# A convolution scan with a fused normalisation: readings planned for both chains, normalising split anew, one VectorE order for all steps

**Trace summary.** How to read it: one execution, slowest core, us unless ns; L and a number is a source line. 1 busy time by engine, 2 the same in 40 slices (tenths; PEclk the granted TensorE clock), 3 DMA queues, 4 the chain that set the end, 5 groups by cost and what they waited for, 6 DMA issues and landing times.

```text
span 2218.8 us, 31771 instructions
## 1 busy us (share of the span) xinstructions
PE 2046.3 (92%) x10066; PEld 1713.2 (77%) x10066; DVE 1944.5 (88%) x3864; ACT 1653.2 (75%) x3080; POOL 560.7 (25%) x341
## 2 busy tenths in 40 slices
PE   2887889999998999999998999999999999998887
PEld 0776777887886788888787778888887887887877
DVE  7887879999997999999897899989989999988997
ACT  6888887678888888568888888758888655644543
POOL 0222222222222222222222222222222222222222
PEclk7998999999999999999999999999999999999999
DMA  9575544445565656236555655425654423423221
GB/s 381 165 226 189 193 140 167 131 133 178 175 201 167 206 171 224 102 112 200 178 178 175 214 178 187 147 89 162 198 180 161 156 89 112 134 67 112 90 90 67
DMA packets 218565, 356.53 MB, mean 161 GB/s; under 512 B 5280, under 2 KB 201888, under 8 KB 218400
## 3 DMA queue, kind: packets, MB, share of 16 engines
q1 hardware_dynamic: 218400, 354.51, 49.1%
HBM read 236.52 MB, written 117.96 MB: 160 GB/s over the span
## 4 chain that ended last, share of the span: by engine, by line
PE 56%; DVE 24%; ACT 10%; issue 9%; DVEq 0%; DMA 0%; POOLq 0%; POOL 0%; ACTq 0%
PE y_ps L375 34%; PE minus_ps L375 11%; PE one_ps L375 10%; DVE z L714 6%; ACT xn L481 6%; DVE e L724 3%; DVE z L726 2%; ACT positive L509 2%; DVE ends L744 2%; DVE part L686 2%; DVE y_ps L700 1%; DVE e L737 1%; DVE part L685 1%; DVE y_ps L690 1%; DVE y_ps L692 1%
## 5 line engine op out<-in xcount | busy, mean ns | idle before, releaser
L365 POOL TENSOR_TENSOR xr<-positive,xr 128x800 f32<-128x800 f32 (+1 forms) x334 | 559.2, 1674 | 1652.0 <-DVE middle L730 1287.6
L375 PE MATMUL y_ps<-ends,w 128*128 128x264 f32 (+1 forms) x4008 | 804.2, 355 | 28.7 <-DVE ends L744 28.7
L375 PEld LDWEIGHTS y_ps<-ends,w 128*128 128x128 f32 x4008 | 669.8, 188 | 144.9 <-issue 44.9
L481 ACT ACTIVATE xn<-xr,norm 128x102 f32<-128x102 f32 x1528 | 767.3, 587 | 1.4 <-DVE norm L673 1.4
L375 PE MATMUL y_ps<-e,w 128*128 128x272 f32 (+1 forms) x2004 | 466.5, 369 | 72.5 <-ACT positive L506 47.7
L375 PE MATMUL minus_ps<-middle,w 128*128 128x272 f32 (+1 forms) x2004 | 458.9, 365 | 20.6 <-DVE part L686 17.4
L375 PE MATMUL one_ps<-middle,w 128*128 128x272 f32 (+1 forms) x2004 | 464.1, 368 | 0.0
L375 PEld LDWEIGHTS y_ps<-e,w 128*128 128x128 f32 x2004 | 348.2, 192 | 149.1 <-issue 56.4
L714 DVE SCALAR_TENSOR_TENSOR z<-y_ps,xn 128x864 f32<-128x864 f32 (+1 forms) x326 | 303.0, 930 | 136.8 <-PE y_ps L375 75.3
L375 PEld LDWEIGHTS minus_ps<-middle,w 128*128 128x128 f32 x2004 | 348.9, 191 | 87.2 <-DVE part L686 28.4
L506 ACT ACTIVATE positive<-y_ps 128x272 f32<-128x272 f32 (+1 forms) x334 | 163.1, 488 | 321.1 <-DVE z L714 297.2
(11 more groups left out here) (66 smaller groups left out, 694.3 us busy)
## 6 DMA issues: line engine op xcount, KB each, us to landing
xr<-in_x SPq DMA_DIRECT2D x96, 1200.0 KB, 8.9
out<-xr SPq DMA_DIRECT2D x96, 1200.0 KB, 6.3
stat_in<-in_x SPq DMA_DIRECT2D x124, 900.0 KB, 5.1
xr<-in_x SPq DMA_DIRECT2D x4, 900.0 KB, 10.9
xr<-in_taps SPq DMA_DIRECT2D x1, 576.0 KB, 13.5
bias_col<-in_bias SPq DMA_DIRECT2D x1, 0.5 KB, 14.7
```

Source lines behind the costliest of these rows:

```text
L365: nc.gpsimd.tensor_tensor(x_row(c, n, lo, hi), positive[lane][:, lo:hi, :], x_row(c, n, lo, hi), ALU.add).then_inc(row_final[lane], 1)
L375: return nc.tensor.matmul(bank, weight, moving, start=start, stop=stop, skip_group_check=True)
L481: last = nc.scalar.activation(rows_n, rows, ACT.Identity, scale=norm[c][:, g % 2, 0, b:b + 1], bias=norm[c][:, g % 2, 1, b:b + 1])
```

**Old kernel.**

| what | value |
|---|---|
| median of 3 runs | 2223.5 us (2222.58 to 2224.07) |
| profiled execution, time and span | 2220.57 us, 2218.8 us |
| PE, DVE, ACT busy over the span | 92%, 88%, 75% |
| mean granted TensorE clock | 0.984 of full speed |
| 150 to 210 us (half steps of chain 0): PE, DVE, ACT busy | 47.11, 46.65, 53.47 us of 60 |
| 560 to 620 us (full steps): PE, DVE, ACT busy | 59.28, 54.70, 52.56 us of 60 |
| 680 to 740 us (full steps): PE, DVE, ACT busy | 53.71, 47.05, 52.19 us of 60 |
| 2000 to 2100 us (half steps of chain 1): PE, DVE, ACT busy | 85.28, 88.75, 49.79 us of 100 |
| VectorE idle, by what ended it: L714 by PE products, L714 by ACT `xn`, L685 by ACT `plus_one`, L685 by PE `minus_ps` | 75.3, 56.6, 34.6, 21.9 us |

**Computes.**

```python
def gn(v, G=32, eps=1e-5):               # mean and variance over 4 channels x 36 x 100
    ...
    return ((g - m) / jnp.sqrt(s + eps)).reshape(v.shape)

def step(carry, x_row):                  # x_row: 64 x 128 x 100
    inp = x_row + carry
    out = relu(conv_row(inp) + bias)     # 9 taps, 128 -> 128 channels, padding 4
    return out, out

out = x + scan(step, zeros, rows_of(gn(x)))
```

**Modification.** Three things are changed. The half images read in each step come from a plan (`readings`) made for both chains, with at most two readings (a sum or a sum of squares) in a step and three in steps 23 to 28; before, each chain read one half image at each of its rows 13 to 28, and where both chains did so, one step held two half images. The eight images of a chunk are normalised in parts of 3, 2 and 3 for chain 0's later chunks (3, 3 and 2 elsewhere), and each part is split into images that come before lane 0's positive part and images that come after it. Half steps use the order of VectorE's work that full steps already had.

```diff
--- before.py
+++ after.py
@@ -35,7 +35,6 @@
     CHUNKS = H // R
     ALL_CHUNKS = GROUPS * CHUNKS
     XS, NS = 3, 2
-    NORM_AT = ((0, 3), (3, 6), (6, 8))
 
 
 
@@ -46,13 +45,12 @@
     BN = 2 * PIECES * 6
 
 
-    TAKES = range(13, 13 + 2 * G)
     AGGREGATE, MEANS, VARIANCES, SCALES = 29, 30, 31, 32
 
 
 
     LANES = (0, 1)
-    LEAD = H - TAKES[0]
+    LEAD = 23
     STEPS = ROWS + LEAD
     MIDDLE = G // 2
     HALVES = ((0, MIDDLE), (MIDDLE, G))
@@ -84,9 +82,31 @@
         g, r = divmod(step - LEAD * c, H)
         return (g, r) if g + 1 < GROUPS else None
 
-    def taken_in(c, step):
-        at = before_next_group(c, step)
-        return (at[0] + 1, at[1] - TAKES[0]) if at and at[1] in TAKES else None
+
+
+
+    readings = {step: [] for step in range(STEPS)}
+
+    def read_from(c, g, first, late=STEPS):
+        step = first
+        for j in range(2 * G):
+            for squares in (False, True):
+                if len(readings[step]) == (3 if step >= late else 2):
+                    step += 1
+                readings[step].append((c, g, j, squares))
+
+    read_from(1, 0, 0)
+    read_from(0, 1, 2 * G, late=LEAD)
+    for g in range(2, GROUPS):
+        read_from(0, g, H * (g - 1) + AGGREGATE - 2 * G)
+    for g in range(1, GROUPS):
+        read_from(1, g, H * (g - 1) + AGGREGATE + 4)
+
+
+    def norm_parts(c, k):
+        if c or R * k <= LEAD:
+            return ((0, 3), (3, 6), (6, 8))
+        return ((0, 3), (3, 5), (5, 8))
 
     x_view = x.rearrange("b c h w -> c b (h w)")
     out_view = out.rearrange("b c h w -> c b (h w)")
@@ -319,10 +339,10 @@
             for slot in range(SLOTS, FIRST_SLOTS):
                 sp.wait_ge(stat_taken[slot], uses[slot])
             for step in range(STEPS):
+                for c, g, j, squares in readings[step]:
+                    if squares and j + 2 < 2 * G:
+                        load_half(c, g, j + 2)
                 for c in CHAINS:
-                    taken = taken_in(c, step)
-                    if taken and taken[1] + 2 < 2 * G:
-                        load_half(c, taken[0], taken[1] + 2)
                     at = before_next_group(c, step)
                     if at and at[1] == AGGREGATE and at[0] + 2 < GROUPS:
                         for j in range(2):
@@ -544,10 +564,25 @@
                 act.wait_ge(var_eps[c], g + 1)
                 nc.scalar.activation(stat[c][:, 3, :], stat[c][:, 2, :], ACT.Sqrt).then_inc(root_ready[c], 1)
 
-            def normalise_next(c, step):
-                k, part = divmod(step - LEAD * c, R)
-                if -1 <= k < ALL_CHUNKS - 1:
-                    normalise(c, k + 1, *NORM_AT[part])
+            def read(c, g, j, squares):
+                if squares:
+                    take_square_sum(c, g, j)
+                else:
+                    take_sum(c, g, j)
+
+
+            def normalised_in(c, step):
+                k, at = divmod(step - LEAD * c, R)
+                if not -1 <= k < ALL_CHUNKS - 1:
+                    return None
+                first, end = norm_parts(c, k + 1)[at]
+                if step >= ROWS or c == 0 and (step >= LEAD or at == R - 1):
+                    split = end
+                elif c == 0 or at == R - 1 and step >= LEAD:
+                    split = end - 1
+                else:
+                    split = first
+                return k + 1, first, split, end
 
             act.wait_ge(warmed, 1)
             nc.scalar.activation(warm[:, 0:1], warm[:, 0:1], ACT.Sqrt)
@@ -564,30 +599,26 @@
             act.wait_ge(weights_loaded, 32)
 
             for step in range(STEPS):
-                halves = [(c,) + taken_in(c, step) for c in CHAINS if taken_in(c, step)]
-                alone = step < LEAD or step >= ROWS
                 take_one(0, step)
                 for c in CHAINS:
                     at = before_next_group(c, step)
                     if at and at[1] == SCALES:
                         roots(c, at[0] + 1)
-                if halves:
-                    take_sum(*halves[0])
+                for reading in readings[step][:1]:
+                    read(*reading)
                 take_one(1, step)
-                if halves:
-                    take_square_sum(*halves[0])
-
-                early = [c for c in CHAINS if not alone and c == 0
-                         or (step + 1 - LEAD * c) % R == 0 and step + 1 < STEPS and work(0, step + 1)[0] == c]
-                for c in early:
-                    normalise_next(c, step)
+                for reading in readings[step][1:2]:
+                    read(*reading)
+                parts = [(c, normalised_in(c, step)) for c in CHAINS if normalised_in(c, step)]
+                for c, (k, first, split, end) in parts:
+                    if first < split:
+                        normalise(c, k, first, split)
                 positive_part(0, step)
-                for half in halves[1:]:
-                    take_sum(*half)
-                    take_square_sum(*half)
-                for c in CHAINS:
-                    if c not in early:
-                        normalise_next(c, step)
+                for c, (k, first, split, end) in parts:
+                    if split < end:
+                        normalise(c, k, split, end)
+                for reading in readings[step][2:]:
+                    read(*reading)
                 positive_part(1, step)
 
         @block.vector
@@ -808,24 +839,14 @@
                 middle_streams(lane, 0)
 
             for step in range(STEPS):
-                if LEAD <= step < ROWS:
-                    outer_outputs(0, step)
-                    last_difference(0, step)
-                    inner_outputs(0, step)
-                    last_difference(1, step)
-                    end_streams(0, step)
-                    end_streams(1, step)
-                    outer_outputs(1, step)
-                    inner_outputs(1, step)
-                else:
-                    last_difference(0, step)
-                    last_difference(1, step)
-                    end_streams(0, step)
-                    end_streams(1, step)
-                    outer_outputs(0, step)
-                    inner_outputs(0, step)
-                    outer_outputs(1, step)
-                    inner_outputs(1, step)
+                outer_outputs(0, step)
+                last_difference(0, step)
+                inner_outputs(0, step)
+                last_difference(1, step)
+                end_streams(0, step)
+                end_streams(1, step)
+                outer_outputs(1, step)
+                inner_outputs(1, step)
                 for c in CHAINS:
                     small_statistics(c, step)
                 if step + 1 < STEPS:
```

**Forecast.** VectorE was taken to bound the half steps, with ScalarE nearly full in the first section, and TensorE the 121 full steps. 26 + 12 + 19 + 19 = 76 us, less 4, gave 2,152 us, between 2,122 and 2,182.

**Effect.** The kernel now needs 4.0% less time.

| | before | after |
|---|---|---|
| median | 2223.04 us (4 runs) | 2135.23 us (4 runs, 2133.62 to 2135.41) |
| ratio, 95% interval | | 0.9604 (0.9587 to 0.962) |
| profiled execution, time and span | 2220.57, 2218.8 us | 2135.41, 2133.7 us |
| PE, DVE, ACT busy, us | 2046.3, 1944.5, 1653.2 | 2025.9, 1906.4, 1651.7 |
| mean granted TensorE clock | 0.984 | 0.991 |

A forecast was written before the change was run, and what follows sets the result against it.

The forecast's parts named there:

- Readings of both chains in one step: Four steps with overlapped readings took 68.5 us where 55.4 is usual; this goes, twice: 26 us.
- First section: First 23 half steps: readings at 13 to 15 and late normalising go, 20 us; steps 23 to 28 return 8: 12.
- Normalising in full steps: Full steps: VectorE's 0.94 us wait every third step goes; per three steps 0.3 us with readings, 1.0 without: 19 us.
- Last section: Last 23 steps: VectorE's outputs before end streams remove PE wait and GpSimd overlap; 8.83 to about 8.0 us, 19 us.
- 4 us less for new collisions: Whole kernel: 4 us taken off the summed gain of 76 us for new collisions.
- The way to end slower: ScalarE, full in steps 23 to 28, delays every third row 1 us more; half steps gain nothing: 2,232 us.

**Why the prediction was right, and where its sizes were off.**

The forecast was 2,152 us, between 2,122 and 2,182, faster; measured were 2135.23 us, 87.8 us less than before and 16.8 us under the forecast. (ScalarE's "positive part" below reads a row's result out of a PSUM bank; a "reading" is one of its passes over a half image for the statistics; a "lane" is one of the two rows worked in a step.) The main cause is that work of ScalarE no longer stands where TensorE and VectorE wait for what comes after it: the new split of normalising, made alone on the kernel before, took 36.2 us off (2221.59 to 2185.36 us), the new plan of readings alone 31.1 us (2222.0 to 2190.90 us). VectorE's new order alone took 13.8 us (2222.0 to 2208.18 us). By section of the run, 29.8 us came from the first 22 half steps, 27.0 us from two groups of four full steps, 21.1 us from the last 23 half steps and 12.5 us from the other full steps; steps 23 to 28 gave back 5.5 us. That the time fell so near the forecast is in part luck: the first section and the last gave 14 us more than forecast, the other full steps 6.5 us less.

**Readings of both chains in one step: 26 us forecast, right.** The four steps took 68.5 and 69.4 us and take 55.4 us each time, 27.0 us together. With the new plan of readings alone, those eight steps became 25.1 us shorter and the kernel took 2190.90 us.

**First section: 12 us forecast, 24.3 measured (29.8 less 5.5 given back). This is the term that was mis-sized.** The forecast took ScalarE as nearly full there and put 20 us on the readings of steps 13 to 15 and the late normalising together, less 8 given back. The readings were the smaller share: their plan alone gave 10.2 us and cost 5.7 in the next six steps. What was priced too low is the place of normalising. Three images of a chain, at one step even six in one row (5.84 us), stood between the positive parts of the two lanes, and TensorE may not begin the second lane's products before its positive part has been read out of PSUM. TensorE waited 0.88 us for it in two steps of three, 3.75 us behind the six images, and twice 4.40 us where two readings stood there with three images; with the plan of readings alone each of these two is 0.88 us or none. Moving some images ahead, with nothing else changed, took 16.3 us off this section: most waits of 0.88 us went, and those of 4.40 and 3.75 us became 2.69 us at most. The forecast named how busy ScalarE was (53.47 of 60 us) and no wait of TensorE for it, while the order of the same work set how long the others waited. VectorE's new order gave 3.3 us there alone and 6.6 us beside the other two parts; the forecast counted nothing for it. The three parts alone sum to 29.8 us there (16.3, 10.2 and 3.3), just what they gave together, but since the order is worth more in company, this sum does not show that they are independent.

**Normalising in full steps: 19 us forecast, 12.5 measured.** The mechanism was right: lane 1's wait of 0.94 us goes, but chain 0's last part of three images makes lane 0's input row wait 1.62 us while readings go on. The forecast counted 0.3 us gained in three such steps; it is 0.1 us (14.6 to 14.5). Without readings it is the 1.0 us forecast. With parts of 3, 3 and 2 images and all else as in the change, the long step only moved to the step before (14.3 to 14.4 us), and the kernel took 2129.32 us: with four images ahead of lane 0's positive part lane 1's row waits again, 0.65 us. In steps with readings the extra image cost time in both places that were tried.

**Last section: 19 us forecast, 21.1 measured, 8.83 to 7.92 us a step where 8.0 was forecast.** The cause named, that VectorE's end streams run beside GpSimd's addition, was shown: with VectorE's order kept and only GpSimd's addition put after the end streams, two of them took 0.82 us instead of 1.65, the section became 13.7 us shorter and the kernel took 2200.47 us. But the forecast gave the whole gain to VectorE's order, and that step was wrong: with the new order alone the section became only 9.3 us shorter, since in two steps of three ScalarE, three images late, brought `plus_one` (its copy of a product plus the bias) 1.12 us after VectorE wanted it; with the new split alone it gained nothing; with the whole change it became 21.1 us shorter.

**4 us less for new collisions: not seen.** The single effects on the whole time (13.8, 31.1 and 36.2 us against the kernel before on the same chips) sum to 81.1 us, less than the 87.8 us of the change, though each is known to about 4 us only. The step lengths are clearer: in the last section the change gave 12.9 us more than the order and the split did singly (21.1 against 9.3 and -1.1), so there the pieces helped one another.

**The way to end slower** needed ScalarE, full in steps 23 to 28, to delay every third row by 1 us more than before, and the half steps to gain nothing. Steps 23 to 28 did cost 5.5 us, but the later long steps did not grow (14.6 to 14.5 us), and the half steps gained in both sections.

**What to carry to other kernels.**

When an in-order engine serves two others, ask for each piece of its work who waits for what stands behind it; moving work that nobody needs yet from in front of a result that frees a bank to a place where the engine would idle was worth 16.3 us in one section here with no work removed. Read the gain of a step by its length, section by section, and not by the sum of an engine's waits, which fell only from 56.6 to 50.3 us. And before an order is changed on one engine, look who will be late for the earlier request: in the last section the order was worth 9.3 us alone and 22.2 us beside the other two parts.

**What the runs showed of the hardware.**

VectorE instructions with two SBUF inputs were held while GpSimd read SBUF: two end streams took 1.65 us beside GpSimd's addition (1.19 us) and 0.82 us without it, and a single difference of 128x144, 0.29 to 0.30 us alone, took 0.59 us beside one. GpSimd's addition took 1.18 to 1.19 us in such a meeting and 1.03 to 1.04 us otherwise. Instructions with one operand in PSUM ran beside the same addition at 0.28 to 0.30 us. The Trainium skill, "SBUF — State Buffer", section "Who interferes with whom", says that a VectorE instruction with two SBUF inputs contends with a GpSimd instruction that reads SBUF for a shared read interface, and that such a shared port is locked for one of them, by order of issue. By this rule the trace agrees to within 0.14 us: with the new split alone, an addition ran from 2075.29 to 2076.48, and two streams of 0.82 us behind it would end at 2077.30; they ended at 2077.16.

TensorE's granted clock fell in long stalls. In the kernel before, TensorE had no products from 188.7 to 193.1 us; the granted clock was 1.00 until 192 us, 0.50 (1.2 GHz, the lower of its two levels) from 193 to 199 us and 1.00 again from 200 us. Six products of 128x136 took 1.57 us in that stretch where they took 0.86 us at the higher level. In the changed kernel the clock was 1.00 throughout from 145 to 200 us. So a part of the gain is a gain in clock. An estimate from the mean clocks (0.984 of 2218.8 us, 0.991 of 2133.7 us) is that the time at the lower level shrank by 33 us, from 71 to 38; since six products take 0.71 us less in each 1.57 us of it, this part is at most some 15 of the 85.1 us. No run measured it apart.
